# Two groups of score maxima, a power on Pool, and first and last layer norms on VectorE in a two-layer decoder

### What does this kernel compute?

```python
def _layernorm(x, axis=-1, eps=1e-05):
    m = jnp.mean(x, axis=axis, keepdims=True)
    v = jnp.var(x, axis=axis, keepdims=True)
    return (x - m) / jnp.sqrt(v + eps)
# s1: rotary attention, 16 heads of width 8
# s2: rotary attention with grouped keys and values, 16 heads
# s3: a tree of gated nodes (8 trees of 255 nodes) as feed-forward
# s4: attention that keeps the 32 largest scores of each row
# e:  entangled cross attention with the context
# d + r + m: 8 dense causal heads and 8 routed heads on the best 32 positions
```

### Which lines change?

The maxima of s1 and s2 go in two groups of eight heads, each with its own split, transpose, copy and DMA and its own semaphore; the third part of a split is written as bfloat16 by the subtraction itself. In the steps of s1 and s2, `v` comes after the second group. On Pool, a norm's inverse root is one `pow` with a tile of -0.5. The norms of batch 0 in s1, s2, s3 and s4, and those of the last batch in e and r, are made on VectorE by the bit trick and Newton steps, tiles included. The order strings of all five engines are other ones.

```diff
+SHARE = H // 2
-    steps += [("s", u) for u in range(H)] + [("v", 0), ("split", 0), ("nT", 0), ("max", 0)]
+    for g in range(2):
+        steps += [("s", u) for u in range(g * SHARE, (g + 1) * SHARE)] + [("split", g), ("nT", g), ("max", g)]
+    steps += [("v", 0)]
...
 def scale_and_shift(mv, ln):
-    v1, y, y2, shift = (ln[:, i, :] for i in range(4))
+    v1, y, shift = (ln[:, i, :] for i in range(3))
     step(pool.tensor_scalar(v1, mv[:, :, 1], 1.0, EPS, ALU.mult, ALU.add))
-    step(pool.tensor_scalar(y.bitcast(I32), v1.bitcast(I32), -0.5, float(0x5F3759DF), ALU.mult, ALU.add))
-    for i in range(3):
-        step(pool.tensor_tensor(y2, y, y, ALU.mult))
-        step(pool.tensor_tensor(y2, y2, v1, ALU.mult))
-        step(pool.tensor_scalar(y2, y2, -0.5, 1.5, ALU.mult, ALU.add))
-        step(pool.tensor_tensor(y, y, y2, ALU.mult))
+    step(pool.tensor_tensor(y, v1, root[:], ALU.pow))
     step(pool.tensor_tensor(shift, mv[:, :, 0], y, ALU.mult))
...
 if kind == "split":
-    nm = h.nmax[:].rearrange("p h a -> p (h a)")
-    pool.wait_ge(s["nmax_made"], (b + 1) * H)
+    nm = h.nmax[:, i * SHARE:(i + 1) * SHARE, :].rearrange("p h a -> p (h a)")
+    parts, rest = h.nparts[:, i], h.nd[:, i]
+    pool.wait_ge(s["nmax_made"], b * H + (i + 1) * SHARE)
...
+    step(pool.tensor_copy(parts[:, 0, :], nm))
+    step(pool.tensor_tensor(rest, nm, parts[:, 0, :], ALU.subtract))
+    step(pool.tensor_copy(parts[:, 1, :], rest))
+    pool.tensor_tensor(parts[:, 2, :], rest, parts[:, 1, :], ALU.subtract).then_inc(s["nmax_split"], 1)
...
+def normalise(b, mv, ln, xn):          # on VectorE
+    v1, y, y2, shift = (ln[:, i, :] for i in range(4))
+    follow(v.tensor_scalar(v1, mv[:, :, 1], 1.0, EPS, ALU.mult, ALU.add))
+    follow(v.tensor_scalar(y.bitcast(I32), v1.bitcast(I32), -0.5, float(0x5F3759DF), ALU.mult, ALU.add))
+    for i in range(3):
+        follow(v.tensor_tensor(y2, y, y, ALU.mult))
+        follow(v.tensor_tensor(y2, y2, v1, ALU.mult))
+        follow(v.tensor_scalar(y2, y2, -0.5, 1.5, ALU.mult, ALU.add))
+        follow(v.tensor_tensor(y, y, y2, ALU.mult))
+    follow(v.tensor_tensor(shift, mv[:, :, 0], y, ALU.mult))
+    for kt in range(2):
+        ins = v.tensor_scalar(xn[:, kt, :], X[:, 2 * b + kt, :], y[:, kt:kt + 1], shift[:, kt:kt + 1], ALU.mult, ALU.subtract)
+    return ins
...
 if kind == "max":
-    sp.wait_ge(s["nT_made"], b + 1)
-    sp.dma_start(h.qs[0][96:99, :, :].rearrange("p h n -> p (h n)"), h.nT[0:96, :]).then_inc(s["maxed"], 16)
+    sp.wait_ge(s["nT_made"], 2 * b + i + 1)
+    sp.dma_start(h.qs[0][96:99, i * SHARE:(i + 1) * SHARE, :].rearrange("p h n -> p (h n)"), h.nT[0:6 * SHARE, i, :])\
+        .then_inc(s[("maxed0", "maxed1")[i]], 16)
...
 if kind == "t":
-    if i == 0:
-        pe.wait_ge(s["maxed"], (b + 1) * 16)
+    if i % SHARE == 0:
+        pe.wait_ge(s[("maxed0", "maxed1")[i // SHARE]], (b + 1) * 16)
```

More of the change, by code:

```diff
@@ new lines @@
+    "sp": ("!!!!!!!!2%%%**%%%25*55*99%%%**555K9KK92%%%5552*9*9%%%**KKK2%%%55*59*9KKK%%%555*299*KKK5559%2%%9**KKK2555V99VKKKV55599KKKVVKKVKVs"
+             "sVssssss"),
+    "pool": ("!H2$A%%%!(($%/%%!666666666666666645(55($7%7%%/!26666666666666666(>(4EEE5EEEEE55KKK7/$7%2QQ6666666666666666Q%QRQQQQ%4QQQQ5R55(>(R"
+             "7!QQQQAQQRQQ7QQRQ$/%EQ%QQE%EEEEEEQQQQRRQQ(QQQR(2Q6666666666666666QQQQRQQQQRHQQQQR>!QQQKQRQQQQRKAQQQQRQQQQRQQQQR$QQQQ%MR/QQQ%%QEE"
+             "E45K55(RQQQQER7EQQ(EEE7QQRQQQQRRQQQQQQQQRQQQQ!QQQQRR2Q/666666666666QQ>QRQQQHRQRQQQQKQQQQKRKQQQQRAQQQQ6R66$QQQQ%%RQQQ4E5%EE55QE6("
+             "2QQEE6666666666666667RQQ76ERE(QQQQMQQQRRQQQQQRQQQRQRQQQQQQQR>QRQQQQQQQQHRQQQQRQQQQ/RKKQQQQRK!QQQ4RQQQQQ55QQQQRR5QQQ$%R7QAQQQRQQQ"
+             "QQR7%%EEEEE2QQQ66666666666666(REEQQER(QQQMQQQQRRQQQ>6QQQQQRQQQQHQRR6QQQQQQQAQQQQR/RQQQQKRKRQQQQQQQQR4QQQQ5RKEQEQQ5EEQQE5QQQRE7ER"
+             "QQQQE7RVQQQQMRQQXRQQQRQQQRQQQ266666666666666QQQQQ66RVRQQQQRQQQQHQQQX>RQQQQQKRKRQQQQRQQQQ^QQQQRAQcRQ4QQQQQQRec5QQQQRVXEEE5E5EQQQQ"
+             "MeREEQQQQEcRQQQQH7ReKRQQQQcQQQQ7RQQQQReQQQQR^QQQQRKQQQQcRKKQQQQ>RecQQQQRQeQQQRcQQQQRecQQQQRVQQQeRQ^QQRQQQQQQcRXRecQQQQMecQQQQRAQ"
+             "QQQRecQQQQRVEEEEEQQQQEERQQQEeRQRQQ^QQQQQQRRQQQQcXHcRQQaKQQeKKVQiRQQQecXQQQQReQQQQRcQQQQmRMeQQQQR^QQQQRcQQQRQecQQQRQecQQQQiRVVQQQ"
+             "QRecQQQmRQiQQQQe^QQQQRRQQQcRQQQQQmRecRQQQQeXQQRQcaiQRQQQQec^^emRcMecXiaecemciecmaeciecmiecem"),
@@ new lines @@
+    "dve": ("!%$$$$$$$$!##%%&&&&&&&&&&&&&&&&%%%%%%####%%%%%%%%%##%%%%%%!/12&&44444444&&&&&&&&&&&&&&6666666666666!666/12&&&&&&&&&&>&&&&&&@A!CD"
+             "CCCCCCCGH666666666666/666612QQQQQQQQQQ&Q&&&&&&&&&&&&&>&&Q66666666666666@QQQAQ66QQQ!QQQCQQDQ/CCCCCCCQQQQQ1&&&&&&&&&&&&&QQGQH&&&2Q"
+             "QQQQQQQQQQQQQ>QQQQ@QQQAQQQQQQQQQQQQQCQ/QQQMDQQCCCCCCCQQ&&&&&&&&&&&&&&&QQ1QQQ66666&666!QQ66666666QQQQQQQQQQQQQQQQQQQGQ2/HQQQQQ>Q1"
+             "QQQ@OA2QQQQQQQQQQQQQQQ!QQQQQQCQDCCCCCCCQ&&&&&&&&&&&&&QQ&Q66666M66666666666Q&Q&QQQQQQQQQQQGQQQQQQHQQQQQQQ>QQQQQQQQQ@QQQQQ/QQAQQQQ"
+             "QOQ1QQQQQQQQQQQQQQ666666666666666QQQQQC6QDQCCCCCCC2M&&&&&&&&QQQ&&QQQQ&&&&&&GQQQQQQQHQQQ>QQ@QQQQAQQQQQQQQQQQQQQ/QQQQQQQQQQC1QQOQQ"
+             "QQDQCCQCCCCCQQQQQQQ6666666666666V6Q66QQQMQQQQQQQGVH2QQQQQZQQQQQQQ]Q^QQQQQQQQQ>QQQQQZQQ@QOQQQQQVQQQQAQQcQQQQQd]Qe^QcCQQDdQeCCCQVQ"
+             "cCQMQQQQCQQQQCQGQHCdQec66666666666666Q66QQQQdQQQQQeQQQQQQQQQQQcQQQd>QQOceQQZQQQdQeQQhcQQQQdQecQ]@QQQ^QAQdQeQQQQQZQQcQQQhdV]e^cQQ"
+             "QdMceQQQQQOdQecQQCQQQdDeCCCCCCCQQQQQQQQQQQQQQQQQQGcQQQHZQdcVQQeahQQQdiQce]QQQQiQd^ceQQQQQQQdMQeZQQQQQnQ]Q^OcQQQhdQecpQQQQdVceQsQ"
+             "QQQdQceQQiQQQQdQeQQnQQQZpQQQQQcQQsQQdQceQQnhiQQdpQeQQcQQQ]dQe^cadseQQQicnhMdecOVpdceadZise]c^dnepcsdhcinepdsecadiencpdsenhps"),
@@ new lines @@
+    "act": ("$C4#%%%+#),$,,,):-,,,,-,,,,.%.-,,,,-..%0+#355)$,,,%,)-,,,.,5-%,,,,8-,..8,,,;;;;%%-<.;;;;0+<;;;;==<;=;;;<=3)?,,,4B,)-,,DCC5CCCC5C"
+             "C,,.-,,,,IJK.-:,,K,,#8-..$0;;5;;%K<8;;L;;+<;;==%3QQQ;QR;4<;;%;;S:<5==QQQQ55QQQQR)?R8,,,,)QQQQS-,,,,R-#.S,B,,.QQQQ,RS$-,,,,8QQQQR"
+             "-..%DC%CC0SCCCCC%QQQQQQQQRST);;;;QQSR<=;;;;QU;;<;;,Q=,,R,SQQQQR<;;;;QQQQR<+==TS,I-SQQQQ,J?KR)QQQQS#,.URKSQQQQ,-R,T,,S,:UQQQQRSQQ"
+             "QQ3-,,,,.BR.-QQKQS.$SQLT%URQQQ4%%QSDCCCQQQQ555R)N0RQQQQCCSR+C8CCQ),;Q;,QQ,S,;RSQQQQ;-,R,,S,8<-,,,,QQQQQQQQ,,R-.S;;;T;QQQQ,R,<;S;"
+             ";U;-...R=<;S;;=QQQ;TQ<==R0Q#QQQSS?UQQQRIQR3JKQQQQSSRQQQQKKTRSQQQQR$+:SQQQQB%QQQQU%4RRDCC5C55CS%)CCCCSTUQQQQ8QQQR;QS,,,,;;R;)8QQQ"
+             "S<-;;;,Q,=,RSQQQQ;S,LRQQQ<Q;;;=;RTSQQQN;Q<R;-S;;QQQQSR.<UQQQQ==,,,,.?SR-.,,,:QQQQQRQQ,TSIQRS-S.QQQQQQQQUR0JK3KRQQQQKS4QQQQR#S5R5"
+             "TSQQQQR+UQQQQR$SQQQQ%%%5S8TLBQQQQ;RSUR;QQQQDCCSCC8;;S<RCCCC)=QQQQQRS;QQQ;;);<;;;;R,<;;;;QQQQ,S<==TR=S,,QQQQS?3RQQQQ-,,,,.,-,QQQQ"
+             ",USR,-,RQ,,T,SUIQQQRQJ-..QQQSR.QQQSQBKQKRQQQKRSSTN0SQQQQRUQQQQ4:R55SS5QQQQRDCCTCUQQQLCCCCQCSQQQQ8RQQQQR;;;;SSR;<QQQQW8R;QQQSQ;;R"
+             ";;<STXYQQQQRZ;QQQ[S;SQR=QQQQ=<;;R;;U=SQQQQTRSWQQX<=QQ3NSIR?QQQQJQQQQKYRZKUSRQQQQR:STQQQSQSRQQ_Q[`UQcRSQB4QQQRSdQQQQcTKU5LfRSQQQQ"
+             "55dDCCCCScCQQQQRgCCfRgNWSSQQQQQQQQdTcRR8IS;;QQQQfRd;;QQQQRS<U8gQQQQ;;;S;JRSQQQQ<;;;;==TR<;;;;f_KS<QQQcQSQQQQ=RXKK=RdUgQQQQScSRYT"
+             "Z?fQQQQdSgQQQ`RQcfgRQQQQU[dcRSSfQQQQSRdWgQQQTQfRXYgZ_QQQQSc[QQQQRSURdCcLfQQQQdcSgNfRQQQQSgRdcBQQQQTSUfRSQQQQdDCSCCCgRCCCWQQQQSQQ"
+             "QRQRfTQQQQSRS_`QQQQ`acRgQQQQXSYZUdcSIRJQQ[KKTUQQSbKfdcRgQQQQjkRllfSQQQQdcSWRXYgSQQQQLTfURdQQQQgmZRSN[QQQQfngo_RQQQQcSRSdQQQcqQfr"
+             "RdQQQcSgQTRfQQQQSdcRjW`gklQQQlQSfRQQQQSdmgSUQQQQnXoYRZqfrgR_[`aSQcQQQQQQTRjSQkllRUdcQQQQmSnRfSoQQQQdgqTRScrQQQQfRdgScQQQQjfUgdkl"
+             "lbf_RgSmcST`anUdNcofjdcWgqXrYfdZgk[llcfjmdngobf_q`acrgklldmcnojqfrdckgllfdmbgncojqfrdkllgfmgnoqr"),
@@ new lines @@
+    "pe": ("#$+tt&&&&&&&&&#&&)&&&&&,$,,,):-,,,,t-,,,,..-,,,,t-..t01+tt#3&&4&&&&&&&&&&)&&&&$,,,,t)-6,6,66,6.6,666-66,66,,,666-8,..8,,,;;;;-<."
+             ";;;;0+<;;;1;==<;&&=&&;&;&;&&<&&=&3&)?&&&&@,,,4,B)C-D,,CCCCFFCCCFF,FFFF,-.,,,t,6I66J6-.:,6,66,6,66#-866..$60;;666;;1<8;L;;PP;+<;;"
+             "==3;;4<;;;;P:S<==&P&&&&&&&&&&&&&&&)?66666666666666@8,P,,,)S-P,,66,,#S-t.,B.,,CS,$-P,,,,8D-P..CCTCCSFC0FFFCC1F&&&&F&&&S&&&&&&PFF)"
+             ";;;;&S&&PP<=;;;;U;;<;;,,=,S,;<P;;;S<P+==,T-ISJ,S?P)@#P.,US,SP-,T,,,:3US-,,,PP,.SB-.C.$LSDTP4UCSCC&&&&&&&&&&&&&&&)PNP0S1FCCF66666"
+             "F&P666S+C8CF66666666),;;,,;,;PS-,F,P,,TS8<-,,,,S,,-PP.;F;;;,,USF<;;;P;F-...S<=;;;;=ST<==#0UP1?SO@PP3tIJSSPTUPS$S:+BPtPS4CDPCCCF&"
+             "&C&&&&F&&&&&&F&)SCCC&F666T66U666666666668P&S;&,,,,;;;)SPF8-<P;;;,,,=,SF;LFSF<;;;PP;=NS;T<;-;;SSP.<U=,=PP,,,.?S-.,,,,:t@SPPTtU-IS"
+             "S.JP3P0tS4OSP1#T+PSUPS$t66666S6666666666S8PPTL;B6CU;DCSCCFF&C&&&&8P&&&;t;P&FFS<&CCCS)F=&&&F&F&&F;;;)S;P<;;;;,P<;;;;,T<==,=P,SUSt"
+             "?3@-,,,.,,P-SP,,,tP,T-,,S,PIUS-J..PB.SNSCPP0tSTtSU14O:tPDCSCSCPTFPUFLFCCCCF666P66S666666668666S;P;;P;St;F<FW;F8FtPSP;S;;;<TXYZ;S"
```

(100 more changed lines are left out.)

56 lines of the change are left out of this document (2 added, 54 removed).

### Where does the old version spend its time?

How to read it: one execution, slowest core, us unless ns; L and a number is a source line. 1 busy time by engine, 2 the same in 40 slices (tenths; PEclk the granted TensorE clock), 3 DMA queues, 4 the chain that set the end, 5 groups by cost and what they waited for, 6 DMA issues and landing times.

```text
span 1397.5 us, 25931 instructions
## 1 busy us (share of the span) xinstructions
PE 1111.4 (80%) x7616; PEld 748.8 (54%) x7616; DVE 1138.6 (81%) x4070; ACT 809.8 (58%) x2063; POOL 796.3 (57%) x1542
## 2 busy tenths in 40 slices
PE   2569898997788678658866776888798898889997
PEld 1334464464554455335535454756676566667775
DVE  4523356999999989999999999999999999985431
ACT  0134455567648656655676555758567576765553
POOL 3323455475654753556446547865766676656642
PEclk8586888698879869868887867989999899999999
DMA  5022123110210130022003000100100000000000
GB/s 173 2 27 31 19 36 53 14 24 15 37 24 3 27 46 2 7 44 24 2 22 105 2 5 24 27 5 21 54 5 1 12 17 9 5 6 4 5 9 8
DMA packets 51755, 33.40 MB, mean 24 GB/s; under 512 B 6240, under 2 KB 50016, under 8 KB 51104
## 3 DMA queue, kind: packets, MB, share of 16 engines
q1 hardware_dynamic: 51616, 31.76, 11.4%
HBM read 11.42 MB, written 1.05 MB: 9 GB/s over the span
## 4 chain that ended last, share of the span: by engine, by line
DVE 36%; PE 30%; POOL 13%; issue 9%; ACT 7%; DMA 3%; SPq 3%; DVEq 0%; POOLq 0%; ACTq 0%
DVE f_rest L1045 12%; DVE f_m L1042 11%; DVE f_s_nmax L848 6%; PE f_ring L1625 4%; SPq L514 3%; PE f_ring L1615 2%; DMA f_s_ks<-f_s_parts 2%; PE f_ring L1410 2%; PE f_ring L1444 2%; ACT f_s_pt L1122 2%; POOL f_prob L776 2%; PE f_ring L1403 2%; PE f_held L1500 1%; PE f_ring L1627 1%; PE f_pT L1759 1%
## 5 line engine op out<-in xcount | busy, mean ns | idle before, releaser
L1045 DVE MATCH_REPLACE8 f_rest<-f_m,f_rest 128x256 f32<-128x256 f32 x768 | 307.9, 408 | 0.0
L1042 DVE MAX8 f_m<-f_rest 128x8 f32<-128x256 f32 x768 | 284.2, 411 | 0.0
L776 POOL TENSOR_TENSOR f_prob<-f_prob,f_prest 128x512 f32<-128x512 f32 x128 | 162.8, 1272 | 106.1 <-ACT f_prest L1333 103.4
L848 DVE TENSOR_REDUCE f_s_nmax<-f_ring 128x2 f32<-128x512 f32 x256 | 157.4, 680 | 47.6 <-PE f_ring L1410 47.2
L1122 ACT ACTIVATE f_s_pt<-f_ring 128x512 f32<-128x512 f32 x256 | 141.3, 610 | 38.6 <-PE f_ring L1434 30.8
L1410 PE MATMUL f_ring<-f_s_ks,f_s_qs 72*128 72x256 bf16 x512 | 122.9, 353 | 31.6 <-DMA f_s_ks<-f_s_parts 13.6
L1333 ACT ACTIVATE f_prest<-f_rest,f_negmax 128x256 f32<-128x256 f32 x256 | 117.0, 512 | 29.3 <-DVE f_rest L1045 17.1
L1326 ACT ACTIVATE f_prob<-f_pS,f_negmax 128x256 f32<-128x256 f32 x256 | 107.9, 480 | 44.6 <-POOL f_negmax L773 26.5
L1759 PE MATMUL f_pT<-ident,f_prob 128*128 128x128 f32 x512 | 96.4, 320 | 32.4 <-POOL f_prob L776 21.8
L1434 PE MATMUL f_ring<-f_s_qs,f_s_ks 99*128 99x256 bf16 x512 | 97.5, 300 | 24.2 <-ACT f_s_pt L1122 11.9
L773 POOL TENSOR_SCALAR f_negmax<-f_m 128x2 f32<-128x2 f32 x128 | 25.1, 196 | 141.3 <-DVE f_rest L1045 134.3
(11 more groups left out here) (285 smaller groups left out, 2640.6 us busy)
## 6 DMA issues: line engine op xcount, KB each, us to landing
f_s_qs<-f_s_parts SPq DMA_DIRECT2D x96, 64.0 KB
f_s_ks<-f_s_parts SPq DMA_DIRECT2D x96, 64.0 KB
f_s_qs<-f_s_parts SPq DMA_DIRECT2D x96, 32.0 KB
f_s_ks<-f_s_parts SPq DMA_DIRECT2D x96, 32.0 KB
f_d_w<-in_dense_w SPq DMA_DIRECT2D x1, 1280.0 KB, 6.5
f_m_w<-in_mosa_w SPq DMA_DIRECT2D x1, 1280.0 KB, 6.9
f_s_w<-in_w SPq DMA_DIRECT2D x3, 384.0 KB, 4.3
f_win<-in_win SPq DMA_DIRECT2D x1, 1024.0 KB, 7.3
```

The lines of the kernel that those rows point to most:

```text
L776: pool.tensor_tensor(prob[:, n % 2], prob[:, n % 2], prest[:], ALU.subtract).then_inc(unit["p_made"], 1)
L848: v.tensor_reduce(h.nmax[:, i, :], bank(c, b, "s", i)[:], AX_X, ALU.max, negate=True).then_inc(s["nmax_made"], 1)
L1042: v.max(m8[:, at, qt, rnd, :], src[:, qt, :]).then_inc(chain["topk"], 1)
L1045: ins = v.match_replace(rest[:, at, qt, :], m8[:, at, qt, rnd, :], src[:, qt, :], LOW)
```

### How long did it take before?

| | before |
|---|---|
| median of 3 runs (lowest, highest) | 1398.59 us (1395.63, 1400.9) |
| the profiled execution's own time | 1400.09 us |
| its span in the trace | 1397.5 us |
| mean granted TensorE clock, share of full | 0.848 |
| DVE busy | 1138.6 us (81%) |
| PE busy | 1111.4 us (80%) |
| ACT busy | 809.8 us (58%) |
| POOL busy | 796.3 us (57%) |
| chain that ended last, by engine | DVE 36%, PE 30%, POOL 13%, issue 9%, ACT 7% |

### What was expected?

The prediction took VectorE's top-k search to set the time from 200 to 1200 us, with gains only on the serial path before and after it. Savings of 11, 8 and 4 us summed to 23 us, so 1376 us, range 1354 to 1396 us.

### Did it help?

New time over old: 0.985, so faster.

The changed kernel took 1377.99 us (median; 1366.89 to 1383.24) against 1397.11 us for the kernel before on the same chip: a ratio of 0.985, with a 95% interval of 0.9819 to 0.9881, so 1.2 to 1.8% faster, 19 us at the medians. The profiled execution took 1383.24 us, span 1381.3 us, granted TensorE clock 0.839 of full. It is the slowest of the four, so parts of the trace are read beside those of the experiments.

The account below looks back on a forecast made before the run.

Parts of the forecast that it names:

- The search on VectorE bounds the middle, the gain must come from the path before it: From 200 to 1200 us VectorE's top-k search sets the time, unshortened; only batch 0's path before and last batch's after shrink.
- Four first norms in series, 2.8 us saved on each by VectorE, 11 us: Ahead of the search, batch 0's four norms moved from Pool (5.8 us) to VectorE (3 us) save 11 us.
- The groups' trip under the maxima, 8 us: In two attention stages, the first group's split, transpose and DMA run under the second group's maxima, saving 8 us in all.
- Two last norms on VectorE, 4 us: At the end, ahead of the write at 1320.69 us, two last norms moved from Pool save about 4 us.
- The power relieves Pool, which is not the limit: In between, norms with one power instead of twelve steps relieve Pool, which is not the limit; no saving in the sum.
- The new orders are the risk: All five engines' new orders might leave VectorE waiting 5% more mid-run: some 50 us lost, about 1425 us; chance of slower 0.10.

### Why was the prediction right in its number and only in part in its terms?

The forecast was 1376 us, 23 us saved; 19 us were. The main cause is that the search starts 24.3 us earlier (221.5 to 197.2 us), by two things: new orders of the engines, and shorter first norms, those of batch 0 in the four stages ahead of the search. Kernels between the two show the steps. With the new orders but the old Pool norms, and the second scores of batch 0 waiting for both groups, the search started at 208.1 us and the kernel took 1396.36 us (0.3% faster than before). With the first norms on VectorE and the groups started early as well, and Newton steps left in the later Pool norms, it started at 198.2 us and took 1383.79 us (1.1%). With the power in the later norms too, which is the changed kernel, it started at 197.2 us and took 1377.99 us (1.5%).

The first norms can be made shorter in another way. With all of them on Pool by the power, and both groups awaited in batch 0, the search started at 197.6 us and the kernel took 1375.05 us. The power with the old orders gave 216.9 us and 1391.55 us. So power and orders are worth more together (1.8%) than one by one (0.6% and 0.3%).

- *The search on VectorE bounds the middle, the gain must come from the path before it.* Mostly right. VectorE was busy, with the search and the maxima of other stages, 195.09 of 200 us before and 192.65 after, and the gain of the changed kernel stands at the search start. But between the first and the last search instruction VectorE also stood idle for 42.0 to 57.2 us in the eight kernels, and there is gain in that too: the power alone, in the old orders, took 5.4 us of it away.
- *Four first norms in series, 2.8 us saved on each by VectorE, 11 us.* Near in size, against the norm that was there: 3.6 us on VectorE for 5.8 us on Pool saves 2.2 us each (a small step with its hand-over took 0.20 us, not 0.165), and in the new orders the search started 9.9 us earlier with the move (208.1 to 198.2 us; the groups' early start was in it, and taking that out of the changed kernel moved the start by 1.3 us). With the new orders and the old norms, the chain that ended last passes all four. It was not true of the old orders, from which the term was worked out: there the chain passes two of the four, and shortening them all by the power started the search only 4.6 us earlier. What the forecast missed is that the power, a part of the same change, brings the Pool norm down to 3.0 us, so that the move saves nothing beside it: with the four norms back on Pool the kernel took 1366.93 us, 11 us less than the changed one. Where batch 0 waits for both groups, the same step gave 1375.05 us for 1378.94 us, with overlapping intervals; that the move costs as much as 11 us stands on one pair of kernels.
- *The groups' trip under the maxima, 8 us.* Wrong here. With both groups awaited in batch 0 the first second-score product came 6.6 us later, the search 1.3 us later, and the time was 1378.94 us against 1377.99 us. With the norms on Pool the early start may be worth more (1366.93 us against 1375.05 us), but those intervals overlap (0.9727 to 0.9804, 0.9756 to 0.9884); that stays open, as does what the groups of the later batches do.
- *Two last norms on VectorE, 4 us.* Nearly all missing. The last of them took 6.4 us on VectorE (1299.42 to 1305.80 us), more than the 5.8 us on Pool before (1316.51 to 1322.27 us), because three of its steps were held up. From the start of the last search instruction to the end it took 123.3 us for 124.8 us, and the six kernels with these two norms on VectorE lie between 123.3 and 125.1 us. No run puts these two alone back on Pool.
- *The power relieves Pool, which is not the limit.* Set at nothing, and too low. Pool was 57% busy, and still the power was worth 8.5 us in the old orders (1391.55 us against 1400.09 us) and, with the first norms on Pool, 21 us in the new ones, where it started the search 10.5 us earlier. Pool works its list in order, and what waits behind a norm waits with it: with the new orders and Newton steps a norm of the third batch held Pool from 75.19 to 80.96 us, and batch 0's second norm, whose statistics were done at 77.17 us, followed at 81.04 us; both are on the chain. For the later norms alone, which is what this step was about, the power was worth 5.8 us in the changed kernel, with overlapping intervals.
- *The new orders are the risk.* Half right. The forecast counted them only as a danger. They took two waits out of the front (5.44 us of VectorE for a Pool norm amid its clears, 4.31 us for TensorE) and, with the groups of the later batches and the last two norms left in, started the search 13.4 us earlier; with the old norms they made the search stretch 8.5 us longer, so 0.3% was left.

So the number was right partly by luck. The term for the first norms came out near its 11 us. Two terms that gave almost nothing (groups and last norms, 12 us) were made up for by two that the sum did not have: the orders, about 4 us in all, and the power in the later norms, about 6 us and not settled.

### What carries over to other kernels?

Price a move of work to another engine against the cheapest form in which the old engine could now do it: here the power and the move were both in the change, each shortened the same first norms, and with the power there the move gained nothing (putting it back saved 11 us in one pair of kernels and nothing clear of noise in another). An engine at half load can still set the time where it works a fixed list and other engines wait for single entries of it: Pool was 57% busy, and its norms stood on the chain. Where a change renews the order lists as well, count waits that an order puts on the path (who waits for whom, in the first stretch) as a term of their own.

### What did the runs show of the hardware?

Small steps on VectorE can be held up by Pool. In the last norm of the routed stage three of the 128x2 steps took 1.20, 1.12 and 0.98 us where the same lines take 0.16 to 0.20 us in the first norms; each ends within 0.04 us of a large tensor operation on Pool. The timelines of the kernel after, VectorE first, then Pool (start us, us, engine line op):

```profile
1299.42 0.17 DVE L820 TENSOR_SCALAR f_r_ln<-f_r_mv 128x2 f32<-128x2 f32 x1
1299.63 1.20 DVE L821 TENSOR_SCALAR f_r_ln<-f_r_ln 128x2 int32<-128x2 int32 x1
1300.86 0.16 DVE L823 TENSOR_TENSOR f_r_ln<-f_r_ln 128x2 f32<-128x2 f32 x1
1301.06 1.12 DVE L824 TENSOR_TENSOR f_r_ln<-f_r_ln 128x2 f32<-128x2 f32 x1
1302.21 0.98 DVE L825 TENSOR_SCALAR f_r_ln<-f_r_ln 128x2 f32<-128x2 f32 x1
...
1305.20 0.60 DVE L829 TENSOR_SCALAR f_xn<-X,f_r_ln 128x128 f32<-128x128 f32 x2
```

```profile
1299.53 1.27 POOL L750 TENSOR_TENSOR f_d_c<-f_d_c,f_d_rope 128x512 f32<-128x512 f32 x1 [0.54 <-ACT f_d_c L1317]
1300.88 1.28 POOL L752 TENSOR_TENSOR f_d_r<-f_d_r,f_d_c 128x512 f32<-128x512 f32 x1
1302.12 1.05 POOL L766 TENSOR_TENSOR f_m_gated<-f_m_pick,f_slots 128x512 f32<-128x512 f32 x1
```

The step at 1300.86 us starts 0.02 us before a Pool operation and takes 0.16 us; the three slow ones start 0.09 to 0.18 us after one. The three cost 2.8 us, more than the 2.2 us that the move saved on the first norm. The same three steps took 1.20 to 1.21, 1.12 and 0.98 us in all six kernels that make this norm on VectorE. The Trainium skill's page "SBUF — State Buffer", section "Who interferes with whom", says that VectorE and GpSimd share a pair of ports under an exclusive lock, that a VectorE instruction with two inputs in SBUF contends with a GpSimd instruction that reads SBUF, and that against a VectorE instruction in a mode that uses both ports, whichever issues first blocks the other for its whole instruction. This trace agrees in the order: the step that began before Pool's was not held up, the three that began after it were. Which mode the two steps with one input (1299.63 and 1302.21 us) ran in, no trace here shows.

The lengths of the search instructions must not be added up. MAX8 had means of 411 and 416 ns in its two groups before and of 418 and 423 ns in the profiled execution after; with MATCH_REPLACE8 the lengths sum to 791.9 and 799.1 us. But the records overlap, and the rounds are equally long. VectorE's timeline, first before, then after (start us, us, engine line op):

```profile
599.68 0.74 DVE L1042 MAX8 f_m<-f_rest 128x8 f32<-128x256 f32 x2
...
601.12 0.74 DVE L1042 MAX8 f_m<-f_rest 128x8 f32<-128x256 f32 x2
```

```profile
602.86 0.75 DVE L1085 MAX8 f_m<-f_rest 128x8 f32<-128x256 f32 x2
...
604.30 0.75 DVE L1085 MAX8 f_m<-f_rest 128x8 f32<-128x256 f32 x2
```

A round of two MAX8 and two MATCH_REPLACE8 starts 1.44 us after the one before it in both. In the search stretch VectorE's busy time, with overlaps counted once, is 1001.99 and 1004.06 us.
